# Decays of a Mamba layer sent through DRAM in four copies instead of one

## The diff under test

The own tokens' decays are written to DRAM four times, by one transfer whose source repeats each row; in the broadcast, each quarter of the partitions reads a copy of its own. The prefix's decays are still written once, but broadcast by one transfer into both halves of the partitions, not by two.

```diff
+COPIES = 4
 def load_decays(n):
     sp.wait_ge(decays_out, 2 * 16)
     heads = slice(n * HEADS // 2, (n + 1) * HEADS // 2)
     sp.dma_start(m[:, n * GROUPS // 2:(n + 1) * GROUPS // 2, :, :].rearrange("p d h t -> p (d h t)"),
-                 decay_rows[0, heads, :].rearrange("h t -> (h t)").partition_broadcast(P)).then_inc(decays_in[n], 16)
+                 own_rows[:, heads, :].rearrange("c h t -> c (h t)").unsqueeze(1).to_broadcast([COPIES, P // COPIES, DIN])).then_inc(decays_in[n], 16)
 def load_carried():
     sp.wait_ge(decays_out, 2 * 16)
-    for a in range(2):
-        heads = slice(a * HEADS // 2, (a + 1) * HEADS // 2)
-        sp.dma_start(cp[HD * a:HD * a + HD, :, :].rearrange("p j t -> p (j t)"),
-                     decay_rows[1, heads, :].rearrange("h t -> (h t)").partition_broadcast(HD)).then_inc(carried_in, 16)
+    sp.dma_start(cp[:, :, :].rearrange("p j t -> p (j t)"),
+                 pre_rows.rearrange("(a j) t -> a (j t)", a=2).unsqueeze(1).to_broadcast([2, HD, DIN])).then_inc(carried_in, 16)
 # scale_carried
-    dve.wait_ge(carried_in, 2 * 16)
+    dve.wait_ge(carried_in, 16)
 # decays
-    act.dma_start(decay_rows[0], decay_t[:, 0, :]).then_inc(decays_out, 16)
-    act.dma_start(decay_rows[1].rearrange("(a j) t -> j a t", a=2), decay_t[:, 1, :]).then_inc(decays_out, 16)
+    act.dma_start(own_rows.rearrange("c h t -> h c t"), decay_t[:, 0, :].unsqueeze(1).to_broadcast([HEADS, COPIES, P])).then_inc(decays_out, 16)
+    act.dma_start(pre_rows.rearrange("(a j) t -> j a t", a=2), decay_t[:, 1, :]).then_inc(decays_out, 16)
 # kernel
-    decay_rows = nc.dram_tensor("decay_rows", (2, HEADS, P), ...)
+    own_rows, pre_rows: nc.dram_tensor of (COPIES, HEADS, P) and (HEADS, P)
```

More of the change, by code:

```diff
@@ L75, with build @@
 assert len(FILLS) == len(FILL_ORDER)
-def build(nc, x, wx, wgu, wz, wd, wo, mi, mo, pack_a_in, pack_b_in, pack_c_in, decay_rows, out):
+def build(nc, x, wx, wgu, wz, wd, wo, mi, mo, pack_a_in, pack_b_in, pack_c_in, own_rows, pre_rows, out):
     with ExitStack() as ctx:
@@ L1283 @@
     out = nc.dram_tensor("out_tokens", (P, HID), F32, kind="ExternalOutput").ap()
-    decay_rows = nc.dram_tensor("decay_rows", (2, HEADS, P), F32, kind="Internal").ap()
-    build(nc, *args, decay_rows, out)
+    decay_rows = [nc.dram_tensor(n, s, F32, kind="Internal").ap() for n, s in (("own_rows", (COPIES, HEADS, P)), ("pre_rows", (HEADS, P)))]
+    build(nc, *args, *decay_rows, out)
     r = run_bass_kernel_spmd(nc, feeds, core_ids=list(range(CORES)))
```

## The computation

```python
xn = layernorm(x)                                  # x: (4, 256, 256)
xz = rmsnorm(xn) @ in_proj_w.T                     # z, xBC, dt of a Mamba-2 layer, 32 heads of 64
xc = silu(causal_conv(xBC, 4 taps) + conv_b)
dt = softplus(dt_proj + dt_bias); A = -exp(A_log)
h_t = exp(A * dt_t) * h_{t-1} + dt_t * x_t (x) B_t   # for each head, state 64 x 64
y_t = h_t . C_t + D * x_t
s1 = xn + rmsnorm(y * silu(z)) @ out_proj_w.T
s = s1 + swiglu_mlp(rmsnorm(s1))
g = silu(moe(xn))                                  # 8 experts, top 2, and a shared one
out = x + s * g
```

## Baseline

| | before |
|---|---|
| median of 3 runs | 90.48 us (90.18 to 100.25) |
| profiled execution's own time | 90.31 us |
| its span, slowest core (core 3) | 88.5 us |
| spans of the 8 cores | 85.3 to 88.5 us |
| PE busy | 83.2 us (94%) |
| DVE, ACT, POOL busy | 53.6, 48.6, 41.6 us |
| DMA | 19.01 MB, mean 215 GB/s |
| granted TensorE clock, core 3 | 1.000 |
| SyncE's wait for the decays' write, core 3 | 14.8 us |
| issue to landing of the two `m` broadcasts, core 3 | 6.9 and 16.2 us |
| first and last start of the scan, core 3 | 32.0 and 50.1 us |

### Profiler output for the unedited kernel

The page is one execution under the profiler, slowest core; times in us unless marked ns, Lnnn a source line. Parts: engine busy times, 40 slices in busy tenths (PEclk is TensorE's granted clock), DMA queues, the critical chain, the costliest instruction groups (busy, mean ns, idle before and its releaser), DMA issues.

```text
span 88.5 us, 1549 instructions; the slowest of 8 cores (85.3 to 88.5 us)
## 1 busy us (share of the span) xinstructions
PE 83.2 (94%) x511; PEld 67.1 (76%) x511; DVE 53.6 (61%) x125; ACT 48.6 (55%) x115; POOL 41.6 (47%) x40
## 2 busy tenths in 40 slices
PE   3968999999999999999999999999999999999970
PEld 1316978898899989987689875998898887445960
DVE  2065070999999699999999996655912020030331
ACT  2313325949999999968915759878700041305210
POOL 0040500880096589456999999579602021400000
PEclk9999999999999999999999999999999999999999
DMA  0979999996079998999999999999997000000002
GB/s 15 298 142 246 298 324 377 313 294 251 19 222 254 276 233 293 300 207 225 185 364 430 348 308 312 318 343 321 359 333 307 4 0 11 0 0 0 0 0 59
DMA packets 4407, 19.01 MB, mean 215 GB/s; under 512 B 496, under 2 KB 1456, under 8 KB 3248
## 3 DMA queue, kind: packets, MB, share of 16 engines
q1 hardware_dynamic: 4016, 18.64, 69.5%
q10 hardware_dynamic: 384, 0.28, 1.0%
HBM read 18.75 MB, written 0.16 MB: 214 GB/s over the span
## 4 chain that ended last, share of the span: by engine, by line
PE 89%; DMA 4%; DVE 3%; POOL 1%; issue 1%; DVEq 0%
PE bank L1019 13%; PE bank L1009 8%; PE bank L1079 8%; PE bank L1119 8%; PE bank L1102 7%; PE bank L983 7%; PE bank L1057 4%; PE bank L1031 4%; PE bank L1047 4%; DMA x_sb<-in_x 4%; PE bank L975 4%; PE bank L1135 4%; PE bank L976 3%; PE bank L977 3%; PE bank L1067 2%; PE bank L1092 2%
## 5 line engine op out<-in xcount | busy, mean ns | idle before, releaser
L353 DVE SCALAR_TENSOR_TENSOR acc<-bank,pack_b,acc 128x255 f32<-128x255 f32 (+2 forms) x36 | 15.0, 473 | 3.1 <-ACT acc L647 2.3
L1019 PE MATMUL bank<-wgu_sb,xr 128*128 128x352 f32 x40 | 12.7, 459 | 0.0
L856 POOL TENSOR_TENSOR acc<-acc,last_tap 128x506 f32<-128x506 f32 x6 | 7.6, 1271 | 9.0 <-DVE acc L353 9.0
L865 POOL TENSOR_TENSOR wx_lo<-wx_sb,wx_hi 128x512 fp32r<-128x512 f32 x6 | 7.6, 1277 | 5.9 <-ACT wx_hi L721 5.9
L647 ACT ACTIVATE acc<-bank,pack_b 128x256 f32<-128x256 f32 x16 | 8.9, 571 | 2.2 <-PE bank L983 2.1
L871 POOL TENSOR_TENSOR m<-m,s_own 128x512 f32<-128x512 f32 x8 | 10.1, 1276 | 0.0
L1019 PEld LDWEIGHTS bank<-wgu_sb,xr 128*128 128x128 f32 x40 | 7.2, 190 | 3.2
L369 DVE TENSOR_TENSOR_SCAN m<-m,bank 128x512 f32<-128x512 f32 x8 | 9.4, 1204 | 0.0
L1009 PE MATMUL bank<-xrT,wz_sb 128*128 128x128 f32 x64 | 7.6, 275 | 0.0
L1009 PEld LDWEIGHTS bank<-xrT,wz_sb 128*128 128x128 f32 x64 | 7.4, 192 | 0.0
L975 PE MATMUL bank<-xrT_hi,wx_hi 128*128 128x256 f32 x24 | 7.4, 308 | 0.0
(11 more groups left out here) (130 smaller groups left out, 164.4 us busy)
## 6 DMA issues: line engine op xcount, KB each, us to landing
wgu_sb<-in_wgu SPq DMA_DIRECT2D x5, 704.0 KB, 11.2
wz_sb<-in_wz SPq DMA_DIRECT2D x2, 1024.0 KB, 14.0
m<-decay_rows SPq DMA_DIRECT2D x2, 1024.0 KB, 11.5
wo_sb<-in_wo SPq DMA_DIRECT2D x2, 1024.0 KB, 24.2
mi_sb<-in_mi SPq DMA_DIRECT2D x2, 1024.0 KB, 25.5
wd_sb<-in_wd SPq DMA_DIRECT2D x1, 1792.0 KB, 22.0
wx_sb<-in_wx SPq DMA_DIRECT2D x3, 512.0 KB, 10.0
cp<-decay_rows SPq DMA_DIRECT2D x2, 512.0 KB, 17.8
```

The costliest lines, as they stand in the source:

```text
L353: ins = dve.scalar_tensor_tensor(a, pb[:, jj * SEQ:jj * SEQ + SEQ - s], conv_w[:, tile, TAPS - 1 - s:TAPS - s], a, ALU.mult, ALU.add)
L1019: ins = pe.matmul(pb[:, 0:BLK], xnT[:, k, :], w[:, gu, k, :], start=(k == 0), stop=(k == KH - 1))
```

## On the chip

The changed kernel takes 142.49 us (median of 4; 139.52 to 144.56) against 90.33 us (median of 4; 89.16 to 100.25).

The account below looks back on a forecast made before the run. It took core 3 as bound by matmuls and core 4, 0.5 us shorter, by the decays' DRAM trip. Core 4's write +0.6 and broadcast -2 were to take 0.3 to 1 us off 90.5: likeliest 89.8 us, 88.8 to 90.9.

Parts of the forecast that it names:

- 1 MB of own decays at about 3 us instead of 5: First own broadcast: four rows read instead of one take 1 MB from about 5 us to about 3 us.
- bound by matmuls and deaf to the transfers: Core 3, the slowest: 89% of its chain is matmuls, DMA 4%, and the decays' DRAM trip is not on it.
- core 3 keeping its 88.5 us: Core 3 keeps its matmul chain and 88.5 us, as its transfers come earlier than TensorE can use them.
- The gain that was counted: First broadcast on core 4: 8.47 us less 2, putting that core some 1.4 us earlier, 88.0 to about 86.6 us.
- a row read 128 times holds the rate down: Slices 18 to 20: reading one 8 KB row 128 times might explain 185 to 225 GB/s, against 430 and 348 behind.
- The term of the write: The own decays' write to DRAM: 96 more packets of 512 B cost an estimated 0.3 to 1 us.
- The rival case of the prediction: Broadcasts stay as they are, the longer write pushes them 1 us back, in full on core 4: 91.3 us; no own chance.

Follow-up runs that it names:

- the own part alone: The changed kernel with the prefix's decays broadcast in two transfers again, the four copies kept; the shortest of three executions took 130.57 us.

## Review

### Why the prediction was wrong

It said 89.8 us, within 88.8 to 90.9, with a chance of 0.07 for slower by over 2%; the kernel took 142.49 us.

**The step that failed: that the new access patterns would be spread over the DMA engines like the old ones.** The prediction set 1 MB of own decays at about 3 us instead of 5, from the rates at which weights pass, and never asked how many of the 16 DMA engines the new pattern reaches. Instead, on the slowest core, the first own broadcast was issued at 25.83 us and the scan that needs it started at 48.97 us, 23 us later. The change puts a dimension of 4 (own tokens) or 2 (prefix) outermost in the source, and only that many engines carry the transfer. This is the main cause of the 50 us: with the same four copies and the same bytes, but the broadcast's two outer dimensions in the other order (32 outside, 4 inside) and the prefix in two transfers, the kernel took 91.51 us; with 4 outside it took 130.57 us. In the stretches where only these transfers and what hangs on the same engines are left, the changed kernel ran at 89 GB/s with a DMA share of 0.24 (four engines of 16), and later at 55 GB/s with a share of 0.13 (two of 16). With the prefix in two transfers, own copies of 4, 8 and 16 gave 130.57, 112.75 and 94.79 us, and the last stretch of loads ran at a share of 0.26, 0.50 and 9 tenths. The prefix's single transfer alone gave 119.37 us, with 30.3 us of waiting for it on the slowest core.

The Trainium skill states this in "DMA: Bandwidth & Descriptors", section "Why a DMA increments its semaphore by 16 and not by 1": the number of engines is the largest up to 16 that divides the slowest dimension that isn't 1 in both the source and the target pattern. The traces agree: 4, 8 and 16 copies against 128 partitions, and 2 for the prefix, would be 4, 8, 16 and 2 engines, and the shares are 0.24 to 0.26 for 4, 0.50 for 8 and 0.13 for 2. That section also says that the lowest-numbered engines are taken, which would put the own and the prefix's transfers onto the same ones; no run here shows the numbers of the engines.

**Why it spread so far.** The prediction had the slowest core bound by matmuls and deaf to the transfers, with core 3 keeping its 88.5 us. That step failed too: already the longer write by itself, 1 us more, made the kernel 2.8 us slower. In the full change three transfers sat on few engines, and the weights behind them have a share on those engines too: the issue of the next two expert blocks took 34.01 us instead of 1.25 us, and every load after it was late. Part of the loss is not idle engines: from 80 to 95 us all 16 were busy at 252 GB/s, where weights had passed at 344 GB/s before. With the two dimensions swapped and the prefix in two transfers weights passed at 359 GB/s, so the low rate comes with the confined transfers; how is open. VectorE on the slowest core waited 26.6 us for the own decays and 28.4 us for the prefix's, one after the other. On the shortest core it was 20.7 and 27.5 us, and even that core became 45.9 us longer than the slowest had been (134.4 - 88.5 us). While TensorE idled, its clock went from 2.4 to 1.2 GHz (0.5 in the profile), which stretched its busy time from 83.2 to 86.2 us, 3 us of some 53. The two parts don't add: the own part alone costs about 41 us, the prefix's about 30, both about 50 us (by the lowest time, 139.52 us). The reason was not isolated: with the own part alone the wait for the own decays is 34.0 to 41.9 us on the 8 cores, in the full change only 17.9 to 26.6 us.

**The gain that was counted, 2 us on the first broadcast, isn't there.** The idea was that a row read 128 times holds the rate down. With the same four copies written, four rows read by all engines gave a first broadcast of 6.1 us in the mean of the 8 cores, against 5.9 us with one row, and a second of 14.9 against 15.3 us. The low rates of 185 to 225 GB/s are real, but they stand in the slices where the second broadcast and the prefix's decays pass. Just behind the issue of the first, at 23.30 us, core 3 of the kernel before moved 300 GB/s:
```profile
25.00:28.00 3.00, 3.00 (x29) 3.00 (x28) 3.00 (x6) 3.00 (x10) 2.85 (x3) 1.00 1.00 300
```
At that rate 1 MB takes 3.5 us, so a gain of 2 us on the first broadcast was never there to be had. What holds the low rates down stays open.

**The term of the write was right, at the edge of its range; what it does to the end was not.** The prediction gave 96 more packets of 512 B 0.3 to 1 us. With the write alone changed, SyncE's wait grew by 1.0 us, but the kernel took 92.6 us and not 89.8 (the mean of 89.42 and 90.16 us beside it). On the slowest core of one execution the scans waited 5.9 us, TensorE ran dry once, and its granted clock showed 0.6 and 0.5 for two slices right after; in another the slowest core was as long at a full clock. The rival case of the prediction, no gain from the copies and a longer write, gave 91.3 us. It was right on both, and 1.3 us short of this run. That a transfer could get fewer engines was in neither case.

### What to carry to other kernels

Before changing the access pattern of a transfer, look at the outermost dimension of its source and of its target: merging two transfers, or giving groups of partitions a copy each, can put a 2 or a 4 there, and a swap of the two outer dimensions of the own broadcast gave back 39 us here at the same bytes. In these profiles a transfer confined to few engines shows as a stretch of low DMA share at a low rate (0.24 at 89 GB/s), behind it long issues on the queue's engine, and late landings of loads that weren't touched. Where weights pass at the same time, the share can look full while the rate is low (1.01 at 252 GB/s). Packets, bytes and the median landing of untouched small loads don't show it.

### What was not expected of the hardware

- A confined transfer holds up its whole queue: the issue of two expert blocks took 34.01 us instead of 1.25 us, and the last loads ended on few engines alone, at 108 GB/s (share 0.26) behind transfers on four and at 54 to 55 GB/s (share 0.13) behind one on two.
- Per engine that is 27 GB/s (108 / 4, and 54 / 2), what one engine has in the best slice of the kernel before, with all 16 at work (430 / 16 = 27 GB/s): with the others idle, an engine did no better than that. While weights passed beside the prefix's confined transfer, all 16 were busy at 16 GB/s each (252 / 16).
- 1 us more until the decays' writes had landed became 2.8 us at the end. In one execution the three slowest cores had mean clocks of 0.979 to 0.981, in the other the slowest had 1.000.
